# Order of the input loads: two weights ahead of the second image, with a semaphore of their own

## What was changed

The loads of the value weights `wv_sb` and of `identity` move from behind image 1's two loads to ahead of them, and count on a semaphore `w_first` of their own. TensorE and VectorE wait for `w_first` where they waited for all weights; TensorE's wait for the rest stands after the last `select_q`, ahead of the steady stream. VectorE keeps a later wait for `w_in` ahead of its first use of `b2_sb`.

```diff
--- before.py
+++ after.py
@@ -338,7 +338,7 @@
         queue_next = nc.dram_tensor("queue_next", (OTHERS - OWN, C, N), F32).ap()
 
 
-        w_mean, w_qk, w_in = fixed("w_mean"), fixed("w_qk"), fixed("w_in")
+        w_mean, w_qk, w_first, w_in = fixed("w_mean"), fixed("w_qk"), fixed("w_first"), fixed("w_in")
         key_ones, v_zero, set_up, chain_s = fixed("key_ones"), fixed("v_zero"), fixed("set_up"), fixed("chain_s")
         warm_set, flags_ready = fixed("warm_set"), fixed("flags_ready")
         place_in, same_set = fixed("place_in"), fixed("same_set")
@@ -382,7 +382,8 @@
         res_ready = [fixed(f"res_ready{b}") for b in range(OWN)]
 
         PIECES = ((1, 0), (1, 1), (0, 0), (0, 1))
-        WEIGHTS = ((wv_sb, wv), (identity, ident), (wp_sb, wp), (gw_sb, gw), (w1_sb, w1), (b1_sb, b1), (w2_sb, w2),
+        FIRST_WEIGHTS = ((wv_sb, wv), (identity, ident))
+        WEIGHTS = ((wp_sb, wp), (gw_sb, gw), (w1_sb, w1), (b1_sb, b1), (w2_sb, w2),
                    (b2_sb, b2))
         W_ALL = 16 * (len(WEIGHTS) + 1)
         WEIGHTS_MORE = ((expert_sb, expert_rows), (b2_tiles_sb, b2_tiles))
@@ -544,8 +545,10 @@
                     cols = slice(half * HALF, (half + 1) * HALF)
                     sp.dma_start(X[:, b, cols], src[b, :, cols]).then_inc(x_in[b][half], 16)
 
-            for b in range(OWN):
-                load_image(b, x)
+            load_image(0, x)
+            for dst, src in FIRST_WEIGHTS:
+                sp.dma_start(dst[:], src).then_inc(w_first, 16)
+            load_image(1, x)
             for dst, src in WEIGHTS:
                 sp.dma_start(dst[:], src).then_inc(w_in, 16)
             sp.dma_start(gb_sb[:], gb.partition_broadcast(P)).then_inc(w_in, 16)
@@ -906,7 +909,7 @@
                 project_pad(1, 1, 1)
                 do_jobs(FIRST_MEANS + 2)
                 project_pad(0, 0, 2)
-                pe.wait_ge(w_in, W_ALL)
+                pe.wait_ge(w_first, 16 * len(FIRST_WEIGHTS))
                 do_jobs(UNIT - 2)
                 for n in range(SHARED + 2):
                     if n < SHARED:
@@ -921,6 +924,7 @@
                 do_jobs(FIRST_MAX)
                 for n in range(SELECT_AHEAD + 1, len(SELECT_ORDER)):
                     select_q(n)
+                pe.wait_ge(w_in, W_ALL)
                 for slot in range(UNIT, SLOTS):
                     a = attended(slot)
                     if a == 0:
@@ -1422,7 +1426,7 @@
                 dve.wait_ge(k0_ready, 1)
                 nc.vector.tensor_tensor(kd, ps[:, PAD_BANKS[1], :], k0, ALU.subtract).then_inc(kd_ready, 1)
                 do_jobs(FIRST_MEANS + 2)
-                dve.wait_ge(w_in, W_ALL)
+                dve.wait_ge(w_first, 16 * len(FIRST_WEIGHTS))
                 nc.vector.tensor_reduce(unit_rows[:], identity[:].rearrange("p (j r) -> p j r", r=VW)[:, :, 0:D], AX.XY,
                                         ALU.add).then_inc(rows_set, 1)
                 dve.wait_ge(rows_set, 1)
```

## The program it belongs to

```python
# x: (16, 96, 32, 32) f32; 8 heads of 12; 4 experts, the best 2 of each token
def reference(x, ...):
    x = x + attention(_gn(x), w_qkv, w_proj, b_proj)
    x = x + mixture(_gn(x), gate_w, gate_b, w1, b1, w2, b2)
    return x

def _gn(v, G=32, eps=1e-05):      # groups of 3 channels
    B_, C_, H_, W_ = v.shape
    g = v.reshape(B_, G, C_ // G, H_, W_)
    m = jnp.mean(g, axis=(2, 3, 4), keepdims=True)
    s = jnp.var(g, axis=(2, 3, 4), keepdims=True)
    return ((g - m) / jnp.sqrt(s + eps)).reshape(v.shape)

def attention(x, w_qkv, w_proj, b_proj):      # over the 1024 places of an image
    b, c, h, w = x.shape
    n = h * w
    xt = x.reshape(b, c, n).transpose(0, 2, 1)
    qkv = jnp.einsum('bnc,oc->bno', xt, w_qkv)
    qkv = qkv.reshape(b, n, 3, NUM_HEADS, HEAD_DIM).transpose(2, 0, 3, 1, 4)
    q, k, v = (qkv[0], qkv[1], qkv[2])
    attn = jax.nn.softmax(jnp.einsum('bhnd,bhmd->bhnm', q, k) * SCALE, axis=-1)
    out = jnp.einsum('bhnm,bhmd->bhnd', attn, v).transpose(0, 2, 1, 3).reshape(b, n, c)
    out = jnp.einsum('bnc,oc->bno', out, w_proj) + b_proj
    return out.transpose(0, 2, 1).reshape(b, c, h, w)
# mixture: a gate picks 2 of 4 experts (96 -> 96 relu -> 96) for each token
```

## The kernel as it stood

| | us |
|---|---|
| median of 3 runs (lowest, highest) | 258.67 (257.43, 259.27) |
| profiled execution: its time, its span on the slowest core (4) | 258.96, 257.1 |
| spans of cores 0 to 7 | 255.3, 252.6, 255.2, 256.5, 257.1, 256.0, 256.7, 256.8 |
| mean granted TensorE clock of cores 0 to 7 (share of full) | 0.984, 0.997, 0.985, 0.985, 0.985, 0.985, 0.986, 0.987 |
| core 4: PE, DVE, ACT, POOL busy | 245.6 (96%), 192.3 (75%), 166.8 (65%), 50.6 (20%) |

### Its profile

How to read it: one execution, slowest core, us unless ns; L and a number is a source line. 1 busy time by engine, 2 the same in 40 slices (tenths; PEclk the granted TensorE clock), 3 DMA queues, 4 the chain that set the end, 5 groups by cost and what they waited for, 6 DMA issues and landing times.

```text
span 257.1 us, 3788 instructions; the slowest of 8 cores (252.6 to 257.1 us)
## 1 busy us (share of the span) xinstructions
PE 245.6 (96%) x1306; PEld 88.9 (35%) x1306; DVE 192.3 (75%) x413; ACT 166.8 (65%) x338; POOL 50.6 (20%) x66
## 2 busy tenths in 40 slices
PE   5899999999999999999999999999999999999981
PEld 1244533233433333232333323233333523234550
DVE  3558849998887898879999987889897243546772
ACT  2399745777776776766778766677877776722520
POOL 6073049708601100400020040002000300000300
PEclk9999959999999999999999999999999999999999
DMA  6425431403580250100000010000001000000202
GB/s 135 93 37 90 124 94 46 137 3 93 128 225 17 85 180 23 44 4 0 0 2 5 3 42 3 0 0 4 3 3 43 4 0 0 0 3 0 61 5 68
DMA packets 8093, 11.60 MB, mean 45 GB/s; under 512 B 3636, under 2 KB 5236, under 8 KB 7708
## 3 DMA queue, kind: packets, MB, share of 16 engines
q1 hardware_dynamic: 7600, 11.17, 17.0%
q10 hardware_dynamic: 468, 0.12, 0.3%
HBM read 7.75 MB, written 2.70 MB: 41 GB/s over the span
## 4 chain that ended last, share of the span: by engine, by line
PE 85%; DVE 9%; DMA 2%; issue 1%; ACT 1%; ACTq 0%; DVEq 0%
PE ps L894 22%; PE ps L870 20%; PE ps L855 20%; PE ps L668 4%; PE ps L804 3%; DVE hm L1447 3%; PE ps L775 2%; DMA place<-in_ident 2%; PE ps L645 2%; PE ps L730 2%; PE ps L744 2%; PE ps L695 2%; PE ps L768 1%; PE ps L719 1%; DVE X L1290 1%
## 5 line engine op out<-in xcount | busy, mean ns | idle before, releaser
L1149 ACT ACTIVATE probs<-ps 128x512 f32<-128x512 f32 x256 | 131.4, 607 | 43.5 <-PE ps L855 43.5
L1447 DVE TENSOR_REDUCE hm<-ps 128x1 f32<-128x512 f32 x224 | 137.5, 680 | 21.5 <-PE ps L870 21.1
L855 PE MATMUL ps<-Qs,Ks 111*128 111x512 bf16 x256 | 91.8, 380 | 0.0
L870 PE MATMUL ps<-Ks,Qs 108*128 108x512 bf16 x224 | 85.1, 387 | 0.9 <-DVE X L1290 0.6
L894 PE MATMUL ps<-probs,V 128*32 128x512 f32 x512 | 62.0, 599 | 0.0
L870 PEld LDWEIGHTS ps<-Ks,Qs 108*128 108x128 bf16 x224 | 22.0, 99 | 56.3 <-DVE hm L1447 33.6
L855 PEld LDWEIGHTS ps<-Qs,Ks 111*128 111x128 bf16 x256 | 24.9, 98 | 32.0 <-ACT probs L1149 12.4
L1565 POOL TENSOR_TENSOR mparts<-mts,ones 16x128 bf16<-16x128 f32 x16 | 6.3, 391 | 138.3 <-ACT mts L1055 137.7
L894 PEld LDWEIGHTS ps<-probs,V 128*32 128x32 f32 x512 | 13.1, 109 | 29.5 <-issue 15.2
L1281 DVE CUSTOM_DVE_ANT_0 probs<-ps,probs 128x512 f32<-128x512 f32 x16 | 10.2, 688 | 3.8 <-ACT probs L1096 2.3
L675 PE MATMUL ps<-Qs 32*128 32x512 f32 x32 | 11.5, 633 | 0.0
(11 more groups left out here) (130 smaller groups left out, 179.3 us busy)
## 6 DMA issues: line engine op xcount, KB each, us to landing
Qs<-q_scratch SPq DMA_DIRECT2D x18, 144.0 KB
Ks<-k_scratch SPq DMA_DIRECT2D x6, 288.0 KB
Ks<-k_first_scratch SPq DMA_DIRECT2D x4, 288.0 KB
q_scratch<-parts_all SPq DMA_DIRECT2D x3, 288.0 KB, 9.3
X<-in_x SPq DMA_DIRECT2D x4, 192.0 KB, 4.1
den<-r_scratch SPq DMA_DIRECT2D x3, 256.0 KB
Ks<-parts_all SPq DMA_DIRECT2D x8, 72.0 KB
k_scratch<-parts_all SPq DMA_DIRECT2D x3, 192.0 KB, 2.4
```

The costliest lines, as they stand in the source:

```text
L855: mm = pe.matmul(ps[:, bank, n * queries:(n + 1) * queries], Ks[0:ROWS, b, g, j, kt * P:(kt + 1) * P], Qs[0:ROWS, b, half, g, j, tile * P: ...
L870: pe.matmul(ps[:, bank_of("search", m), :], Qs[0:PAIRS, b, half, g, h, qt * P:(qt + 1) * P], Ks[0:PAIRS, b, g, h, kh * HALF:(kh + 1) * HAL ...
L1149: nc.scalar.activation(probs[:, a % PROB_BUFS, j, :], ps[:, SCORE_BANKS[HG * a + j], :], ACT.Exp, scale=SCALE).then_inc(exp_done, 1)
L1447: nc.vector.tensor_reduce(hm[u % 2][:, h, qt, kh:kh + 1], ps[:, bank_of("search", n), :], AX.X, ALU.max).then_inc(max_done, 1)
```

## Measured

The kernel needs nearly the same time, 0.25% less.

The kernel takes 257.88 us (median of 22 runs, 256.71 to 258.44) against 258.50 us before, measured beside it in as many runs. The ratio is 0.9975, with a 95% interval of 0.9964 to 0.9986: about 0.62 us faster. Ratios here leave out executions in which one die showed a lower granted clock and ran longer, so that they can differ from the quotient of the two medians in the last digits.

What follows compares the result with a forecast made beforehand. Bound: a serial chain at the start, from image 0's statistics to the padded projections, then TensorE without pause. Removed wait 0, later image 1 0, earlier `place` 0.4: 258.67 - 0.4 = 258.3 us, between 256.3 and 259.8.

Steps and rivals of the forecast that it cites:

- the wait for all nine weights: At the first use of identity and value weights: removing this wait saves 0 on core 4; only core 2 idles, 0.52 us.
- Image 1 two slots later costs nothing: Image 1's loads, issued about 0.94 us later, arrive near 7.5 us, before their statistics start at 10.17 us; nothing lost.
- `place` lands "somewhat sooner": On the other queue, `place` may land sooner with 100 KB of weights replacing image 1's packets for two slots; counted 0.4 us.
- The bound of 1.7 us on core 4: Most that an earlier `place` could gain: the mean starting near 5.6 us, when the scaled matrix is ready, not 7.29.
- The slower side: Strongest slower way: `place` lands 1 us later on the slowest core and the clock drop near 31 to 38 us deepens: 260.2 us.

## Afterwards

### Why the prediction was right, and what it under-sized

**Main cause.** The gain of 0.62 us (257.88 against 258.50 us, ratio 0.9975, 0.9964 to 0.9986) is the earlier landing of a 1.1 KB load, `place`, on ScalarE's queue. VectorE needs it to spread image 0's statistics, and a serial chain hangs on it. Image 1's 384 KB on SyncE's queue now starts two slots later, so that less of it is under way beside `place`. On core 4 `place` lands 3.9 us after issue instead of 5.6 (all cores: 3.8 to 4.4 instead of 4.5 to 5.9), VectorE's wait for it falls from 1.12 to 0.22 us on average over the cores, and the first mean matmul starts 0.84 us sooner (6.77 to 5.93 us). Shown by four runs: with the semaphore split alone, image 1 first, the kernel took 1.0009 of before (0.9996 to 1.0023); with two unrelated weights (49.5 KB) ahead of image 1 it took 0.9965 (0.9951 to 0.9979); with the whole change and the old wait put back, 0.9968 (0.9951 to 0.9985). The fourth, the order alone, measured 0.9994 (0.9973 to 1.0015), which by itself tells nothing, but its mean matmul starts at 5.99 us as well. With only `place` issued ahead of the averaging matrix, the other load of the mean, that matrix landed late in its place and nothing was gained (1.0006, 0.9993 to 1.0018). That fewer packets beside it are what lets `place` land sooner is inferred from these runs; no run varied their number with the order kept.

The Trainium skill, "DMA: Bandwidth & Descriptors", section "Queues, rings and completion order", has each of the 16 DMA engines take turns between the queues at packet granularity, and has a completion count up only after every earlier write of that engine, across its queues. By that rule a small load waits for the big packets beside it, whichever queue it is on; the trace agrees (5.6 us with image 1 directly behind, 3.9 us with it two slots later), though no run here tells the taking of turns from the late count.

**Step: the wait for all nine weights, which the change removes, is worth 0 on the core that sets the end.** Right as far as the timings resolve. Before the change only core 2 showed it, 0.52 us. With it put back into the new order it came to 0.76 to 1.14 us on four cores, where the chain in front was shorter, and the ratio stayed at 0.9968: those cores began early, and the latest core (first `difference`, the first matmul of the search, at 14.27 us) did not wait at all. The same program written the other way, only the order of the loads changed in the kernel before, measured 0.9994; the two together give about 0.998 (an estimate), so that a price of up to about half a microsecond is not excluded.

**Step: image 1 two slots later costs nothing.** Right in effect. Its statistics start with no wait on core 4 at 8.69 us, although VectorE gets there 1.48 us sooner than before (10.17 us). The margin was smaller than the median landing time that the prediction used (4.1 us) made it look: on core 1 the last half landed 6.9 us after its issue and VectorE waited 0.48 us for it, though without delay to that core's first `difference`.

**Step: `place` lands "somewhat sooner", counted as 0.4 us.** The mechanism was right, the term too small. The 0.4 us was a guess between 0 and 1.7 that no row gives, and the stated range, 256.3 to 259.8 us, holds the old time too, so that the time alone would have proved little; the four runs under the main cause carry the mechanism. The mean matmul starts 0.84 us sooner on average and 1.31 us sooner on core 4 (7.29 to 5.98 us), and the time falls by 0.62 us. The bound of 1.7 us on core 4 was not reached, for a reason that the prediction had left out: with `place` in time there, the start is set by image 0's second half, whose statistics on core 4 could only start at 4.92 us, after a wait for that load. So it is on four cores; on the other four `place` is still what VectorE waits for, 0.32 to 0.60 us.

**Where the rest of the 0.84 us went.** Between the mean and the first projection stand eight filler matmuls, whose results are not used. They take 1.90 us on some cores and up to 3.61 us on others. When they are slow the projection starts 3.85 us after the mean, when fast 2.93. After the change five cores are slow, before it four, two of those in part; so this stretch grew from 3.32 to 3.51 us on average, and the first `difference` gained 14.44 - 13.78 = 0.66 us. That is close to the 0.62 us timed, with a steady stream behind it that did not change (214.7 and 214.2 us from the first score to the end on the slowest cores). The closeness is in part luck: one execution of each kernel was profiled, and such starts vary. With the semaphore split alone the profiled mean matmul started at 6.48 us, 0.29 sooner than before, and the kernel was no faster. Nor does the start of `difference` alone order the cores: after the change core 2 is the last to start it (14.63 us) and ends at 254.5 us, ahead of all others, with a granted clock of 0.89 from 26 to 42 us where core 6 has 0.79. Cutting the fillers to four was no way to the rest: it made the kernel 1.3% slower, the projections then taking 3.63 us instead of 1.94.

**The slower side.** The prediction named a later `place` and a deeper fall of the clock near 31 to 38 us, together 260.2 us; that lies outside its own range, and no row gives the part of the clock. Neither came: the slowest core has a granted clock of 0.79 from 26 to 42 us both before (core 4) and after (core 6). In the profiled execution after, all eight cores show that fall (mean clocks 0.984 to 0.991), where core 1 had been spared before (0.997, 252.6 us). This is not the change's doing: in 17 of the 22 timed executions after it at least one core has a mean clock of 0.993 or more.

### What to carry to other kernels

- At a kernel's start, look for the smallest load that a chain waits for, and ask what large transfers on any queue are under way until it lands. To issue it one slot sooner gave no gain that the timing shows while the other load that the chain needs went one slot later (ratio 1.0006); to issue the big, later-needed transfer two slots later did.
- A wait that shows idle time on one core, or on four, is worth little unless a core that ends last makes it. Compare the start of the next serial piece over all cores before giving it a price.
- When a chain is shortened, read what ends the wait in its place: here image 0's second half on four of the eight cores, then fillers that hold the next step.

### What the runs showed of the hardware

The same eight 128x512 bf16 fillers took 1.90 us on some cores and 3.61 us on others of one run, while the row of the granted clock says 1.00 in both. Here core 0 after, with the 3.61 us, then core 4, with the 1.90 us (stretch, its length, busy times of PE, PEld, DVE, ACT and POOL, then granted clock, DMA share, GB/s):

```profile
6.00:8.00 2.00, 2.00 (x7) 0.82 (x7) 1.00 (x6) 0.50 (x2) 0.00 (x0) 1.00 1.00 234
```

```profile
6.00:8.00 2.00, 2.00 (x10) 0.83 (x10) 0.99 (x5) 0.50 (x2) 0.00 (x0) 1.00 0.90 259
```

The fillers start 0.43 us apart on core 0 and 0.22 us apart on core 4. 512 columns at 1.2 GHz are 512 / 1.2 = 427 ns, so those of core 0 ran at the lower of the two levels, and that row doesn't show it so early in the span. The Trainium skill, "TensorE: Matmul & The Clock Gate", section "Wait — 56ns, not 53.3ns?", gives 426.7 ns from start to start for 512 columns at the lower level and 215.7 at the upper; the traces agree (0.43 us on core 0, 0.22 on core 4). Which of the two a core gets after a mean matmul near 6 us changed from core to core and run to run, and it moves that core's chain by 0.92 us, more than the whole change. What decides it was not tried here.

A later clock fall, between 26 and 42 us, differs from core to core as well: core 1 of the kernel before was at 1.00 throughout, core 4 at 0.79 on average (the figure ahead of DMA share and GB/s):

```profile
26.00:42.00 16.00, 16.00 (x69) 6.25 (x67) 14.50 (x31) 11.62 (x24) 10.20 (x11) 1.00 0.37 101
```

```profile
26.00:42.00 16.00, 16.00 (x65) 6.89 (x64) 11.44 (x29) 8.73 (x17) 6.43 (x9) 0.79 0.32 87
```

From the first `difference` to the first score core 1 needed 37.78 - 13.66 = 24.1 us and core 4 42.40 - 15.21 = 27.2 us. Those 3.1 us are five times what the change gained.
